# Layer-0 attention scores in two 64-row tiles of TensorE, with the two kinds of score product issued in turn

### What does this kernel compute?

```python
scores = jnp.einsum('bhqd,bhkd->bhqk', Q, K) * (1.0 / math.sqrt(D_K))   # D_K = 16, 16 heads, s = 1024
causal = jnp.tril(jnp.ones((s, s), bool))
scores = jnp.where(causal[None, None], scores, -jnp.inf)
probs = jax.nn.softmax(scores, axis=-1)
att = jnp.einsum('bhqk,bhkd->bhqd', probs, V)
...
x = x + s * g          # then the second layer
```

### Which lines change?

`qz` is packed as `kz` is: two heads in 128 rows, no zeros. Each score product uses only the 64 rows of its head, so even heads use rows 0 to 63 of TensorE and odd heads rows 64 to 127. Since the lag of 37 is odd, `pieces(n)` and `scores(n - 37)` are always in different halves. They become generators and are issued in turn, one product of each at a time. A mask is now two products of 64 rows and 64 columns each, from factors (`rank`, `tri`) that GpSimd builds in 24 small instructions and a memset. In `norm_project0` the zero fills are gone, and the transposed q and k are evicted in four full 128-row copies per token tile, three on ScalarE and one on VectorE; before it were four on ScalarE (two of 64 rows) and two of 64 rows on VectorE.

```diff
+def causal_factors(pool, rank, tri, ident, masks, done):
+    pool.memset(rank[:, :, :], 0.0).then_inc(done, 1)
+    pool.wait_ge(done, 3)
+    for at in (0, 64):
+        own = slice(at, at + 64)
+        for n, to in ((0, 0), (1, 63), (2, 0), (3, 64)):
+            pool.tensor_copy(rank[own, n, to:to + 64], ident[own, at:at + 64]).then_inc(done, 1)
+        for n, src in ((0, at), (1, at + 1), (2, P + at), (3, P + at)):
+            pool.tensor_copy(tri[own, n, :], masks[own, src:src + 64]).then_inc(done, 1)
+    pool.wait_ge(done, 19)
+    for at in (0, 64):
+        first = slice(at, at + 1)
+        pool.memset(rank[first, 1, 0:64], 1.0).then_inc(done, 1)
+        pool.memset(rank[first, 2, 0:64], 0.0).then_inc(done, 1)
+        pool.memset(rank[first, 2, 64:P], 1.0).then_inc(done, 1)
+        pool.memset(tri[first, 2, :], MASKED).then_inc(done, 1)
+    pool.wait_ge(done, 27)
...
-                dve.memset(f32(qz[64:128, 0:EVEN_BY_DVE:2, :]), 0.0).then_inc(zeroed, 1)
-                pool.memset(f32(qz[0:64, 1::2, :]), 0.0).then_inc(zeroed, 1)
-                act.activation(qz[64:128, EVEN_BY_DVE::2, :], zero[64:128, 0:1].unsqueeze(2)
-                               .broadcast_to([64, (H0 - EVEN_BY_DVE) // 2, T]), ACT.Copy).then_inc(zeroed, 1)
...
-                        for b in range(2):
-                            dve.wait_ge(tp_ready, 4 * (t - LAG) + b + 1)
-                            dve.tensor_copy(qz[64:128, 8 * b + 1:8 * b + 8:2, tok(t - LAG)],
-                                            tp[b][:, :].rearrange("p (a c) -> p a c", a=4)[64:128]).then_inc(tp_dve, 1)
+                        dve.wait_ge(tp_ready, 4 * (t - LAG) + 2)
+                        dve.tensor_copy(qz[:, 4:8, tok(t - LAG)], tp[1][:, :].rearrange("p (a c) -> p a c", a=4))\
+                           .then_inc(tp_dve, 1)
...
+                def masked(bank, at, own, kind):
+                    for part in range(2):
+                        yield pe.matmul(bank[:, at + 64 * part:at + 64 * part + 64], rank[own, 2 * kind + part, :],
+                                        tri[own, 2 * kind + part, :], start=False, stop=part == 1)
 
                 def pieces(n):
                     p, u, hh = units[n]
                     h = HG * PHASES[p][0] + hh
+                    own = slice(64 * (h % 2), 64 * (h % 2) + 64)
                     bank, at = bank_free(("S", n)), 0
-                    for i, k, w in MAX_UNITS[PHASES[p][1]][u]:
-                        diag = (i + 1) * P == k + w
-                        last = pe.matmul(bank[:, at:at + w], qz[:, h, i * P:i * P + P], kz[:, h // 2, k:k + w],
+                    unit = MAX_UNITS[PHASES[p][1]][u]
+                    for i, k, w in unit:
+                        diag, final = (i + 1) * P == k + w, at + w == width(unit)
+                        last = pe.matmul(bank[:, at:at + w], qz[own, h // 2, i * P:i * P + P], kz[own, h // 2, k:k + w],
                                          start=True, stop=not diag)
+                        if final and not diag:
+                            last.then_inc(pieces_ready, 1)
+                        yield
                         if diag:
-                            last = pe.matmul(bank[:, at + w - P:at + w], ident_bf[:, :], mask[:, :], start=False, stop=True)
+                            for part, last in enumerate(masked(bank, at + w - P, own, 0)):
+                                if final and part == 1:
+                                    last.then_inc(pieces_ready, 1)
+                                yield
                         at += w
-                    last.then_inc(pieces_ready, 1)
...
-                        last = pe.matmul(R[n % NR][:, at:at + w], kz[:, h // 2, j * P:j * P + P], qz[:, h, q:q + w],
-                                         start=True, stop=q != j * P)
-                        if q == j * P:
-                            last = pe.matmul(R[n % NR][:, at:at + P], ident_bf[:, :], mask_t[:, :], start=False, stop=True)
+                        last = pe.matmul(R[n % NR][:, at:at + w], kz[own, h // 2, j * P:j * P + P], qz[own, h // 2, q:q + w],
+                                         start=True, stop=not diag)
+                        ... (the same order of products and yields as in pieces, with masked(R[n % NR], at, own, 1))
...
                 for step in range(STEPS):
-                    if step < ALL:
-                        pieces(step)
-                    if 0 <= step - LAG < ALL:
-                        scores(step - LAG)
+                    in_turn = zip_longest(pieces(step) if step < ALL else (), scores(step - LAG) if 0 <= step - LAG < ALL else ())
+                    for _ in in_turn:
+                        pass
```

More of the change, by code:

```diff
@@ L6 @@
 from contextlib import ExitStack
+from itertools import zip_longest
 import numpy as np
@@ L109, in norm_project0 @@
     PER_BANK = NT // PROJ
-    EVEN_BY_DVE = 4
+    TP_ACT = (0, 2, 3)
     with Scope(nc) as s:
@@ L131, in norm_project0 @@
         w_lo_done = {e: s.sem(f"n0_w_lo_{e}") for e in ("pool", "dve")}
-        zeroed, ones_done, zero_done = s.sem("n0_zeroed"), s.sem("n0_ones_done"), s.sem("n0_zero_done")
+        ones_done, zero_done = s.sem("n0_ones_done"), s.sem("n0_zero_done")
         masks_done = s.sem("n0_masks_done")
@@ L196, in to_rows @@
                             pe.wait_ge(lo_done, b + 1)
-                        else:
-                            pe.wait_ge(tp_act, 4 * (t - 1) + b + 1)
-                            if b < 2:
-                                pe.wait_ge(tp_dve, 2 * (t - 1) + b + 1)
+                        elif b in TP_ACT:
+                            pe.wait_ge(tp_act, 3 * (t - 1) + TP_ACT.index(b) + 1)
+                        else:
+                            pe.wait_ge(tp_dve, t)
                         z = pairs((zq if b < 2 else zk)[:, t % 2])
@@ L332, in _ @@
                 pool.wait_ge(*w["rest_loaded"])
[L333 to L337, removed]
+                pool.tensor_copy(w["mask1"][:, :], w["masks"][:, 2 * P:2 * P + T // QB]).then_inc(masks_done, 1)
                 pool.tensor_copy(w["ident_bf"][:, :], ident[:, :]).then_inc(masks_done, 1)
+                causal_factors(pool, w["rank"], w["tri"], ident, w["masks"], masks_done)
                 pool.wait_ge(w_hi_done, 3)
@@ L362, in _ @@
             def _(act):
-                act.wait_ge(zero_done, 1)
-                act.activation(qz[64:128, EVEN_BY_DVE::2, :], zero[64:128, 0:1].unsqueeze(2)
-                               .broadcast_to([64, (H0 - EVEN_BY_DVE) // 2, T]), ACT.Copy).then_inc(zeroed, 1)
                 act.wait_ge(small_done, 1)
@@ L382, in _ @@
                     if t >= 2:
-                        for b in range(4):
+                        for b in TP_ACT:
                             act.wait_ge(tp_ready, 4 * (t - 2) + b + 1)
[L385 to L392, removed]
+                            act.activation((qz if b < 2 else kz)[:, 4 * (b % 2):4 * (b % 2) + 4, tok(t - 2)],
+                                           tp[b][:, :].rearrange("p (a c) -> p a c", a=4), ACT.Copy).then_inc(tp_act, 1)
                     if t < NT:
@@ L399, in _, with attention0 @@
                             act.activation(halves(t, a)[0], rotated(t, a, 2), ACT.Copy).then_inc(z_hi_done, 1)
-def attention0(nc, qz, kz, vz, v_raw, ident, ident_bf, mask, mask_t, att):
+def attention0(nc, qz, kz, vz, v_raw, ident, rank, tri, att):
     PHASES = ((0, 0), (0, 1), (1, 0), (1, 1), (2, 0), (2, 1), (3, 1), (3, 0))
@@ L487, in _ @@
                             row = 64 * (h % 2) + 3 * DH0 + n
-                            sp.dma_start(f32(qz[row:row + 1, h, c * HALF:c * HALF + HALF]),
+                            sp.dma_start(f32(qz[row:row + 1, h // 2, c * HALF:c * HALF + HALF]),
                                          m_rows[at:at + QBLOCKS, p % 2, :]).then_inc(m_placed[p % 2], 16)
@@ L527, in scores @@
                         pe.wait_ge(exp_done, n - NR + 1)
-                    at = 0
-                    for j, q, w in EXP_UNITS[PHASES[p][1]][u]:
-                        last = pe.matmul(R[n % NR][:, at:at + w], kz[:, h // 2, j * P:j * P + P], qz[:, h, q:q + w],
-                                         start=True, stop=q != j * P)
-                        if q == j * P:
-                            last = pe.matmul(R[n % NR][:, at:at + P], ident_bf[:, :], mask_t[:, :], start=False, stop=True)
+                    at, unit = 0, EXP_UNITS[PHASES[p][1]][u]
+                    for j, q, w in unit:
+                        diag, final = q == j * P, at + w == width(unit)
+                        last = pe.matmul(R[n % NR][:, at:at + w], kz[own, h // 2, j * P:j * P + P], qz[own, h // 2, q:q + w],
+                                         start=True, stop=not diag)
+                        if final and not diag:
+                            last.then_inc(scores_ready, 1)
+                        yield
+                        if diag:
```

(15 more changed lines are left out.)

### Where does the old version spend its time?

How to read it: one execution, slowest core, us unless ns; L and a number is a source line. 1 busy time by engine, 2 the same in 40 slices (tenths; PEclk the granted TensorE clock), 3 DMA queues, 4 the chain that set the end, 5 groups by cost and what they waited for, 6 DMA issues and landing times. The chain is left out here.

```text
span 443.6 us, 7517 instructions; the slowest of 8 cores (437.5 to 443.6 us)
## 1 busy us (share of the span) xinstructions
PE 381.3 (86%) x2190; PEld 263.1 (59%) x2190; DVE 270.2 (61%) x534; ACT 203.1 (46%) x380; POOL 74.0 (17%) x76
## 2 busy tenths in 40 slices
PE   0396898998999999899896889998878789899997
PEld 0175795555466555445353777887667556466664
DVE  2888957976766767666201577455889734275640
ACT  5336773035654655554774443335423422444330
POOL 8356840000000000000000063020423204000000
PEclk9996999579999999899999899999969999999999
DMA  7500000000000000000000899400000000500000
GB/s 163 144 0 2 1 1 2 1 0 3 4 0 3 4 0 2 4 0 3 3 1 1 262 328 344 185 2 0 0 2 0 0 3 0 191 0 0 2 1 12
DMA packets 5558, 18.58 MB, mean 42 GB/s; under 512 B 1296, under 2 KB 2704, under 8 KB 4752
## 3 DMA queue, kind: packets, MB, share of 16 engines
q1 hardware_dynamic: 5520, 18.11, 12.8%
HBM read 17.84 MB, written 0.13 MB: 41 GB/s over the span
## 5 line engine op out<-in xcount | busy, mean ns | idle before, releaser
L627 DVE TENSOR_REDUCE a_part<-a_A 128x4 f32<-128x512 f32 (+1 forms) x160 | 97.3, 635 | 41.5 <-PE a_A L512 29.8
L598 ACT ACTIVATE a_prob<-v_raw 128x512 f32<-128x512 f32 (+1 forms) x160 | 83.2, 557 | 74.5 <-PE v_raw L533 50.3
L509 PE MATMUL a_A<-kz,qz 128*128 128x512 f32 (+2 forms) x192 | 78.7, 447 | 1.7 <-DVE a_part L627 1.1
L530 PE MATMUL v_raw<-qz,kz 128*128 128x512 f32 (+2 forms) x192 | 70.3, 404 | 4.2 <-DMA qz<-a_m_rows 4.2
L509 PEld LDWEIGHTS a_A<-kz,qz 128*128 128x128 f32 x192 | 40.8, 215 | 27.6 <-issue 26.4
L530 PEld LDWEIGHTS v_raw<-qz,kz 128*128 128x128 f32 x192 | 38.0, 200 | 12.1 <-issue 11.0
L550 PE MATMUL a_O<-a_prob,vz 128*32 128x512 f32 (+3 forms) x384 | 39.7, 501 | 1.4 <-ACT a_prob L598 1.4
L1599 POOL TENSOR_TENSOR wkv_hi<-x_tok,zero 128x1024 fp32r<-128x1024 f32 x2 | 5.0, 2482 | 190.2 <-DMA x_tok<-in_wkv 190.2
L512 PE MATMUL a_A<-mask,ident_bf 128*128 128x128 bf16 x128 | 31.0, 242 | 0.0
L533 PE MATMUL v_raw<-mask_t,ident_bf 128*128 128x128 bf16 x128 | 28.3, 233 | 0.0
L1464 DVE TENSOR_REDUCE a_neg_max<-a_S 128x1 f32<-128x256 f32 (+3 forms) x16 | 13.2, 824 | 20.2 <-PE a_S L1368 20.2
(11 more groups left out here) (208 smaller groups left out, 787.2 us busy)
## 6 DMA issues: line engine op xcount, KB each, us to landing
wf<-in_wf SPq DMA_DIRECT2D x6, 384.0 KB, 6.8
wq<-in_wq SPq DMA_DIRECT2D x1, 2048.0 KB, 28.2
a_wo<-in_wo SPq DMA_DIRECT2D x1, 2048.0 KB, 8.0
wd<-in_wd SPq DMA_DIRECT2D x1, 1792.0 KB, 25.5
wg<-in_wg SPq DMA_DIRECT2D x1, 1760.0 KB, 15.9
wu<-in_wu SPq DMA_DIRECT2D x1, 1760.0 KB, 21.1
first<-in_x_tok SPq DMA_DIRECT2D x4, 256.0 KB, 7.2
qz<-a_m_rows SPq DMA_DIRECT2D x64, 2.0 KB
```

The costliest lines, as they stand in the source:

```text
L509: last = pe.matmul(bank[:, at:at + w], qz[:, h, i * P:i * P + P], kz[:, h // 2, k:k + w], start=True, stop=not diag)
L530: last = pe.matmul(R[n % NR][:, at:at + w], kz[:, h // 2, j * P:j * P + P], qz[:, h, q:q + w], start=True, stop=q != j * P)
L598: act.activation(prob[:, n // HG % RING, hh, 0:w], R[n % NR][:, 0:w], ACT.Exp).then_inc(exp_done, 1)
L627: dve.tensor_reduce(part[:, c, g % 2, hh, slot:slot + w // P], A[ring_index["S", step] % NA][:, 0:w].rearrange("p (b x) -> p b x", x=P), AX.X,
```

### How long did it take before?

| what | before |
|---|---|
| time, median of 2 runs | 444.68 us (444.11 to 445.26) |
| the profiled execution, its own time | 445.12 us |
| its span on the slowest core | 443.6 us |
| spans of the 8 cores | 437.5 to 443.6 us |
| mean granted clock of the 8 cores | 0.946 to 0.965 |
| busy: TensorE matmul | 381.3 us (86%) |
| busy: TensorE weight load | 263.1 us (59%) |
| busy: VectorE | 270.2 us (61%) |
| busy: ScalarE | 203.1 us (46%) |
| busy: GpSimd | 74.0 us (17%) |
| L627 maxima (VectorE), 160 reduces | 97.3 us busy, 635 ns each, 41.5 us idle before |
| L598 exponentials (ScalarE), 160 | 83.2 us busy, 557 ns each, 74.5 us idle before |
| L509 and L530, score products, 192 each | 78.7 and 70.3 us busy |
| L512 and L533, mask products, 128 each | 31.0 and 28.3 us busy |
| L550, products with the values, 384 | 39.7 us busy |
| L324, GpSimd zeros into `qz`, 64x8192 | 6.92 us, from 3.79 us on |
| L364, ScalarE zeros into `qz`, 64x6144 | 5.32 us, from 2.53 us on |

### Faster or slower?

Faster: a run takes 1.2% less time than it did.

| | before | after |
|---|---|---|
| time, median | 445.76 us | 439.13 us |
| ratio to before, 95% interval | | 0.988 (0.984 to 0.992) |
| span of the slowest core, profiled execution | 443.6 us | 437.7 us |
| spans of the 8 cores, their mean | 437.5 to 443.6, 440.9 us | 425.5 to 437.7, 432.6 us |
| mean granted clock of the 8 cores | 0.946 to 0.965 | 0.897 to 0.936 |

A forecast was written before the change was run, and what follows sets the result against it. TensorE bounds attention before, VectorE after (0.65 us a step, 0.74 taken). Savings of 27 us in the middle, 2 opening, 4 closing, 2 projection sum to 35 (410 us); less 6 for the clock, 416 us, range 403 to 438.

The forecast's parts named there:

- TensorE bounds the middle stretch, and the tiles overlap: Layer-0 attention, 100 to 200 us: TensorE, busy 95.1 us, is the bound; the two kinds of product will run side by side.
- A step of 0.74 us with both kinds, 27 us saved in the middle, 4 in the closing steps: Attention: some 123 steps with both kinds save 0.22 us each, 27 us; closing steps overlap neighbours and give about 4 us.
- 6 us off for the clock, because less work on TensorE may lower it: Whole kernel: 6 us taken off the 35 us gain for a lower granted clock, as the opening at 0.70 suggests.
- The row it was drawn from: Profile row of the opening before the change: clock 0.70, taken to suggest that less TensorE work lowers the granted clock.
- The remark that half the clock for long stretches would leave the kernel near 440 us: Whole kernel: half the clock for long stretches would leave it near 440 us; no separate chance given.
- Weight loads close to the bound, if serial: 100 to 200 us: about 148 more mask loads of 96 ns bring weight loads from 54.4 to 68.6 us, 0.66 a step.
- 2 us in the opening, 2 us in the projection, GpSimd's small copies in its idle time: Opening regains about 2 of 4.6 us idle VectorE; projection evictions give about 2; GpSimd's copies fall into idle time.
- The strongest way to slower, no overlap and 459 us: Half-height tiles do not overlap, doubled masks add 14 us of loads to TensorE, 459 us; slower by over 2% had 0.09.

### Why was the prediction wrong: the step got less fast than thought, and the clock took two thirds of the gain?

Predicted were 416 us (403 to 438), measured 439.1 us against 445.8 before. The direction was right, the size was not. Two terms of the sum failed: the length of a step, and what the lower clock costs.

**The main cause of the outcome.** The overlap of the two kinds of product did work, but TensorE's granted clock fell at standstills that the faster steps had lengthened, and this took two thirds of what the overlap had gained. "Low-clock time" is here the time at which the granted clock was 0.5, between the start of the first and the end of the last exponential; the "mean core" is the mean of the eight. After the change that stretch of exponentials took 128.0 us + 0.35 x the core's low-clock time, a line through the eight cores of one execution. At the low-clock time of the kernel before, 4.8 us, this gives 129.7 us, where the kernel before took 146.5 us: 16.8 us gained.

The lag between the two kinds (maxima of step n beside scores of step n - 37) is counted in steps, and the DMAs that bring the maxima back take their time in us: 6.1 us from the first issue to the product that waits, before and after. The work goes in eight phases (four heads and one half of the queries each), and in a phase of 28 steps the DMAs have six steps, which is 5.8 us with steps of 0.97 us and 4.9 us with steps of 0.82 us. So TensorE stood still ahead of the first score product of each long phase, for up to 2.3 us (1.8 before) and 7.3 us in all on the slowest core (4.2 before). At these standstills the granted clock fell to 0.5 for 3.4 to 13.7 us each. The low-clock time rose from 4.8 to 37.2 us in the mean core, at 0.35 us lost for each: 11.5 us. That leaves 5.3 us there; with 0.8 us in the opening and 1.9 us ahead of attention this makes up nearly all of the 8.3 us that the mean core gained.

With the lag alone raised from 37 to 41 steps the waits were gone, no core's clock fell between the opening and 200 us, and the kernel took 429.2 us; the kernel before took 439.2 us with the same lag. The standstills are not the whole of the clock's loss, though. Of the 32.4 us by which the low-clock time rose, 23.5 us lie between 100 and 206 us, where the standstills are, and 7.8 us belong to the low stretch that starts in the opening, which lasted 27 to 34 us (14 to 17 us before). With a lag of 41 the changed kernel still had 12.9 us and the kernel before 0.0 us. Why the low stretch of the opening lasts longer after the change stays open.

The Trainium skill describes such a case on "TensorE: Matmul & The Clock Gate", section "HAM oscillation — how this bites in real kernels": waits of TensorE for a DMA make the clock gate throttle it again, at each tile anew. The trace agrees for 22 of 24 long standstills of the eight cores. The waits there are given as some 3 to 5 us; in this kernel 1.9 to 2.3 us were enough, and 1.8 us in the kernel before.

Step by step, as the prediction had it:

- **TensorE bounds the middle stretch, and the tiles overlap.** Right. Two 64-row products start in the same moment (111.96 us), and the next pair follows 0.3 us later. With the two kinds put into the same 64 rows a step took 0.889 and not 0.816 us.
- **A step of 0.74 us with both kinds, 27 us saved in the middle, 4 in the closing steps.** The first term that was mis-sized. At full clock the step took 0.816 us, and the two stretches together gave 16.8 us, not 31. The prediction took VectorE's 0.65 us as the bound and added 0.09. In the trace VectorE runs dry for 0.48 us ahead of a group of four reduces (0.47 us ahead of the next), as the 1.06 us of products with the values stand in TensorE's queue and only three banks bridge them. With these products issued in two halves, the steps of the wide units went from 0.787 to 0.736 us. With the standstills gone (lag 41) the mean step was 0.797 us. The rest of the distance to 0.65 us was not taken apart.
- **6 us off for the clock, because less work on TensorE may lower it.** The second mis-sized term, 11.5 us in the mean core, and its mechanism was incomplete: it had no standstills in it. The row it was drawn from did not bear it out either: in that opening, at a clock of 0.70, TensorE was busy for 26.5 us of 28, the same share as in the middle (95.1 of 100). Less work alone did not lower the clock between 100 and 200 us: with lag 41, TensorE was busy for 88.6 us of 100 and the clock was 1.00. The remark that half the clock for long stretches would leave the kernel near 440 us came close to what happened, but it stood beside the sum, without a price from a row and without the standstills. Work behind a standstill can shorten the low stretch: behind the standstill of 2.0 us near 135 us it was 10.2 us in five of the eight cores after the change, and 3.4 us or nothing with an extra product of 256 columns ahead of each unmasked score product. Behind the third standstill, near 198 us, the same extra products left it at 6.8 to 13.7 us in six cores.
- **Not in the prediction: the slowest core counts.** How long each stretch stays low differs from core to core. The spans spread over 12 us (425.5 to 437.7), before over 6 us. The mean core gained 8.3 us, the slowest 5.9 us.
- **Weight loads close to the bound, if serial.** Did not come about: 320 mask loads of 97 ns each came, about as worked out, but weight loads were busy for only 49.7 us of 100, less than the 54.4 us of before, as those of the two halves overlap.
- **2 us in the opening, 2 us in the projection, GpSimd's small copies in its idle time.** About right: the opening went from 23.9 to 23.1 us, attention began 1.9 us earlier, and GpSimd started the first rotation at 26.57 us, before at 27.32 us.
- **The strongest way to slower, no overlap and 459 us.** Did not come about. Even with both kinds of a step in the same 64 rows, so that they could not overlap, the kernel took 448.1 us.

### What carries over to other kernels?

A software pipeline whose lag is counted in steps loses its cover when the steps get faster: after any change that shortens a step, look at the waits for each round trip of fixed duration (here DMAs that take 6.1 us from the first issue) and set the lag anew. Look at the granted clock per window before and after, and at what TensorE did just ahead of each fall; a short standstill costs itself and then several us at half clock. When a bound engine is relieved, its neighbour's busy time alone can be too low a bound: here the step stayed 0.16 us above VectorE's 0.65 us, and halving the block of products that stood in TensorE's queue took 0.05 us off the wide steps.

### What did the runs show of the hardware?

- A standstill of TensorE of 1.9 to 2.3 us brought the granted clock from 1.0 to 0.5 in 22 of 24 cases, and it then stayed there for 3.4 to 13.7 us, though TensorE was busy for most of that time (4.33 us of 5 at a clock of 0.50). In the kernel before it did so at 1.8 us in every core, for 3.4 us. With lag 41 no fall came at standstills of up to 1.2 us between 100 and 206 us; after the change falls did come in two cores near 102 us, behind standstills of 1.1 and 1.2 us.
- One us at half clock cost 0.31 to 0.36 us in this stretch, not the half, in the seven kernels whose cores differ enough to tell. VectorE and ScalarE, whose speed the clock leaves alone (reduces of 512 columns took 688 ns before and 685 ns after), presumably hide part of it.
- The low stretch that starts in the opening lasted until 89 to 94 us before and 92 to 96 us with every score product issued twice. With half-height products issued once it lasted longer: until 94 to 101 us after the change, 97 to 113 us with lag 41, 100 to 112 us with one kind issued after the other, and, with both kinds in the same 64 rows, 116 to 122 us in seven cores, although TensorE was busy there for 95.7 us of 100. Why it rises at so different times is open. Every kernel here had a low stretch in the opening, so its fall was not explained by any of these runs.
- The changed kernel, on the same inputs, had mean granted clocks from 0.884 to 0.940 on its cores over eleven executions; in six of them the core with the lowest one was also the slowest.
